# A per-token table laid out as head, rank, key instead of key, head, rank, ahead of a turn on TensorE

### Which function is being tuned?

```python
sim1 = jnp.einsum('bthd,hkd->bthk', q[..., 0, :], keys[:, :, 0, :])   # 32 keys a head
sim2 = jnp.einsum('bthd,hkd->bthk', q[..., 1, :], keys[:, :, 1, :])
s1, i1 = jax.lax.top_k(sim1, K)                                      # K = 8
s2, i2 = jax.lax.top_k(sim2, K)
all_sc = (s1[..., :, None] + s2[..., None, :]).reshape(b, t, H, K * K)
fs, pk = jax.lax.top_k(all_sc, K)
...
hidden = jax.nn.gelu(jnp.einsum('btd,bthkd->bthk', xn, wd), approximate=False)
hidden = hidden * jax.nn.relu(fs)
return jnp.einsum('bthk,bthkd->btd', hidden, wu)
```

### What was edited?

The element of head `h`, rank `r` and key `b` of a token's table moves from place `b*64 + h*8 + r` to place `(h*8 + r)*32 + b`. VectorE's sum and threshold passes go through the table in the new order, and the weights of the turn become every 32nd element, starting at key `b`.

```diff
@@ l0_turn_scored (TensorE)
                     for t in range(TB):
                         ins = mm(bank[6 + c % 2][t * RANKS:(t + 1) * RANKS, k * P:(k + 1) * P],
-                                 scored[:, t, b * RANKS:(b + 1) * RANKS], ident, start=True, stop=True)
+                                 scored[:, t].rearrange("p (n b) -> p b n", b=NKEYS)[:, b], ident,
+                                 start=True, stop=True)
                 ins.then_inc(s.l0_mT_ps, 1)
@@ l0_scored (VectorE)
-                g = scored[:, t].rearrange("p (b h r) -> p h b r", h=PH, r=TOPK)
-                tt(g, bc(tp[:, :, 0, :], 2, NKEYS), bc(sm[:, :, 1, :], 3, TOPK), ALU.add).then_inc(s.l0_sum, 1)
+                g = scored[:, t].rearrange("p (h r b) -> p h r b", h=PH, r=TOPK)
+                tt(g, bc(tp[:, :, 0, :], 3, NKEYS), bc(sm[:, :, 1, :], 2, TOPK), ALU.add).then_inc(s.l0_sum, 1)
                 v.wait_ge(s.l0_sum, i * TB + (t + 1))
                 for h in range(PH):
                     ins = stt(g[:, h], g[:, h], tau[:, t * PH + h:t * PH + h + 1], g[:, h], ALU.is_ge, ALU.mult)
                 ins.then_inc(s.l0_mask, 1)
```

### What does the profiler show before the change?

The page is one execution under the profiler, slowest core; times in us unless marked ns, Lnnn a source line. Parts: engine busy times, 40 slices in busy tenths (PEclk is TensorE's granted clock), DMA queues, the critical chain, the costliest instruction groups (busy, mean ns, idle before and its releaser), DMA issues.

```text
span 1378.0 us, 54315 instructions
## 1 busy us (share of the span) xinstructions
PE 1098.7 (80%) x23560; PEld 776.8 (56%) x23561; DVE 908.0 (66%) x3456; ACT 577.5 (42%) x1205; POOL 108.7 (8%) x125
## 2 busy tenths in 40 slices
PE   1677688888888887879797978788888888667996
PEld 1455555656565656565656565656565555334885
DVE  2677786868676777677777677686777763341553
ACT  1243344454535362727171717171726252322442
POOL 1000000000000000000000000000000000053775
PEclk9678899999989998989898989998999889755998
DMA  9200000000000000000000000000000000511332
GB/s 257 78 3 6 3 7 6 7 6 7 7 6 2 11 2 11 2 11 2 12 2 11 2 8 5 7 6 7 6 7 6 7 6 7 188 39 43 49 49 28
DMA packets 33549, 32.13 MB, mean 23 GB/s; under 512 B 4016, under 2 KB 28368, under 8 KB 33072
## 3 DMA queue, kind: packets, MB, share of 16 engines
q1 hardware_dynamic: 23584, 17.52, 4.5%
q0 software_dynamic: 7456, 9.46, 3.5%
q10 hardware_dynamic: 2288, 1.85, 0.5%
HBM read 17.80 MB, written 11.48 MB: 21 GB/s over the span
## 4 chain that ended last, share of the span: by engine, by line
PE 55%; ACT 15%; DVE 13%; issue 9%; POOL 4%; ACTq 1%; DMA 1%; POOLq 0%; DVEq 0%
PE banks L648 11%; PE banks L611 7%; PE banks L631 7%; PE banks L501 6%; ACT split L777 4%; PE banks L454 3%; POOL out_dram L377 3%; ACT scoredT L777 3%; PE banks L479 3%; DVE hid L1119 2%; PE banks L549 2%; ACT QT L777 2%; PE banks L456 2%; ACT KT L777 2%; PE banks L540 2%
## 5 line engine op out<-in xcount | busy, mean ns | idle before, releaser
L1187 DVE TENSOR_REDUCE smax<-banks 128x6 f32<-128x768 f32 x128 | 120.8, 956 | 89.9 <-PE banks L458 89.9
L648 PE MATMUL banks<-up,hid 32*64 32x128 f32 x4096 | 146.7, 311 | 35.7 <-DVE hid L1119 35.6
L648 PEld LDWEIGHTS banks<-up,hid 32*64 32x64 f32 x4096 | 143.1, 159 | 39.5 <-issue 39.5
L777 ACT ACTIVATE scoredT<-banks 128x512 f32<-128x512 f32 x128 | 135.3, 1060 | 68.5 <-PE banks L611 68.5
L611 PE MATMUL banks<-cst,scored 128*64 128x128 f32 x2048 | 143.6, 284 | 10.0 <-DVE scored L1103 9.4
L611 PEld LDWEIGHTS banks<-cst,scored 128*64 128x64 f32 x2048 | 112.7, 140 | 59.2 <-issue 36.8
L501 PE MATMUL banks<-pT,vaug 128*32 128x256 f32 (+1 forms) x1024 | 117.2, 353 | 26.5 <-ACT pT L901 26.5
L777 ACT ACTIVATE nmT<-banks 128x256 bf16<-128x256 bf16 x16 | 6.2, 385 | 313.4 <-PE banks L465 313.4
L901 ACT ACTIVATE pT<-banks 128x768 f32<-128x768 f32 x128 | 103.5, 808 | 78.0 <-PE banks L487 77.9
L631 PE MATMUL banks<-scoredT,chosenT 64*32 64x32 f32 x8192 | 103.4, 203 | 40.7 <-issue 36.3
L362 POOL DMA_INDIRECT xsorted<-scoredT,dest_u x31 | 30.2, 974 | 1196.4 <-DVE dest_u L1249 1187.2
(11 more groups left out here) (198 smaller groups left out, 1873.8 us busy)
## 6 DMA issues: line engine op xcount, KB each, us to landing
xs<-xsorted SPq DMA_DIRECT2D x39, 65.0 KB
xsorted<-hid POOLq DMA_DIRECT2D x5, 455.0 KB, 7.5
up<-in_L_ffn_expert_up POOLq DMA_DIRECT2D x4, 512.0 KB, 16.6
xn1rows<-xn SPq DMA_DIRECT2D x16, 128.0 KB, 1.8
out_dram<-xall SPq DMA_DIRECT2D x16, 128.0 KB, 2.2
scored<-in_L_ffn_w SPq DMA_DIRECT2D x1, 2048.0 KB, 10.4
xall<-in_L_attn_hidden_states SPq DMA_DIRECT2D x3, 640.0 KB, 32.9
chosenT<-in_shape_constants SPq DMA_DIRECT2D x1, 1024.0 KB, 20.0
```

Source lines behind the costliest of these rows:

```text
L648: ins = mm(bank[4 + r][r % 2 * GROUP:(r % 2 + 1) * GROUP, 0:D], hid[r * NKEYS:(r + 1) * NKEYS, c, k * GROUP:(k + 1) * GROUP], up[r * NKEYS ...
L777: return act.activation(o, i_, ACT.Copy)
L1187: v.reduce_max(smax3[:, c], banks[:, b:b + 2, 0:384].rearrange("p e (n k) -> p e n k", n=3), axis=AX_X).then_inc(s.l1_max, 1)
```

### How long did it take before?

| what | value |
|---|---|
| median of 3 runs | 1376.82 us (1373.2 to 1379.31) |
| profiled execution, its own time | 1379.84 us |
| profiled execution, span | 1378.0 us |
| granted TensorE clock, mean | 0.886 of full speed |
| TensorE matmul / weight load busy | 1098.7 us (80%) / 776.8 us (56%) |
| VectorE busy | 908.0 us (66%) |
| ScalarE busy | 577.5 us (42%) |
| GpSimd busy | 108.7 us (8%) |

### What was expected?

The prediction took TensorE to bound the stretch of the turns: 94 fills at 0.26 us more add 24 us, or 43 us at 0.90 ns per column, against 1377 us without slowdown. It forecast 1402 us, range 1379 to 1438.

### What happened to the run time?

Slower: a run takes 1.1% more time than it did.

| what | before | after |
|---|---|---|
| median | 1375.01 us (1367.95 to 1379.31, 4 runs) | 1389.79 us (1388.5 to 1390.1, 4 runs) |
| span of the profiled execution | 1378.0 us | 1386.7 us |
| its mean granted TensorE clock | 0.886 | 0.900 |
| TensorE matmul / weight load busy | 1098.7 / 776.8 us | 1111.1 / 800.2 us |
| VectorE busy | 908.0 us | 907.6 us |

The ratio is 1.0111 with a 95% interval of 1.0066 to 1.0156: slower by 15 us, between 9 and 21. The two profiled executions differ by 8.7 us only, because that of before, 1379.84 us, was one of the longer ones of its kernel, and that of after, 1388.5 us, the shortest. All instruction counts of the engines are as before.

What follows compares the result with a forecast made beforehand.

Steps and rivals of the forecast that it cites:

- VectorE gains nothing: VectorE's masking pass: runs of eight cost no penalty, 1.05 ns per further element, so contiguous writing has none to remove.
- TensorE bounds the stretch: At the turn, L611: 7% of the chain, about 96 us, or 94 of the 128 fills at 1.02 us.
- a doubling of the load: Turn's weight load at 128-byte steps: if loads double, a fill gains 8 x 32 ns = 0.26 us, 94 fills 24 us.
- A 64-column load weighs 32 ns: Turn's weight load, from L575's 160 ns against 128 ns: 64 further columns cost 32 ns, so loads aren't hidden.
- 94 of the 128 fills push the end: Turn's fills at L611 on the chain: 94 longer fills cost 24 us if loads double, 43 us at 0.90 ns per column.
- its dearest case: Turn's weight load: each column pays 0.90 ns, so a fill gains 0.46 us and 94 fills 43 us.
- The strongest way to no slowdown: TensorE's weight load: one rate at any step, or hidden under the other half's matmul; 1377 us; within 0.5% had chance 0.17.

### Why was the prediction right in sign and range, and what in its sum was off?

The main cause of the slowdown is TensorE's weight load of columns that lie 128 bytes apart. One load of 64 columns takes a median of 222 instead of 137 ns, the 16 instructions of a fill take 1.29 instead of 1.09 us, and the kernel goes from 1375.01 to 1389.79 us (ratio 1.0111, 1.0066 to 1.0156). With neighbouring columns loaded again and everything else of the change kept, the ratio to the kernel before was 1.0018 (0.9982 to 1.0054); with the far columns alone and the table in its old order it was 1.0110 (1.0032 to 1.0188).

**VectorE gains nothing: right.** The sum and threshold passes take 2288 and 480 ns in both orders. VectorE's share of the chain rose from 13% to 16%, but not through the new order: it was 13% with the new order and neighbouring columns, and 15% with the old order and far columns.

**TensorE bounds the stretch, and the load becomes dearer: right, but dearer than thought.** The prediction took ScalarE's writes as its guide: 0.90 ns more per element at 128-byte steps, or a doubling of the load. For 64 columns these are 58 and 32 ns; TensorE's load grew by 85 ns, 1.3 ns each.

**A 64-column load weighs 32 ns, is not hidden, and doubling it costs a fill 0.26 us: this step failed in its mechanism.** It compared 160 ns per matmul with 128 weight columns (another matmul of the kernel, line L575) with 128 ns for 64 (the turn, L611). Both were means over runs too short for that: in the trace's records at 2.4 GHz the four matmuls of L575 start 213 or 214, then 111 or 112 ns apart, and those of one half in L611 start 160 ns apart at first and then every 109 ns. So with 128 weight columns instead of 64 the pace differs by 2 to 3 ns, not by 32. The next load starts within 3 ns of the matmul before it and runs while that one does; only the start of a run shows it. The Trainium skill (TensorE: Matmul & The Clock Gate, Back-to-back issue gap) says that the spacing in a stream of loads and matmuls is set by both of them, pipelined; that the pace of the turn rises from 109 to 127 ns with a slower load, as told next, agrees.

With far columns the load no longer fits in the pace of the matmuls: the first gap grows from 160 to 232 ns and the later ones from 109 to 127. That gives (232 - 160) + 6 x (127 - 109) = 180 ns, and with the last matmul, 18 ns longer, about the 0.20 us that a fill grew. So the load grew by far more than the estimated 32 ns, and most of that was hidden; that 8 x 32 ns came near 0.20 us is luck. From which length on a load shows is open: the loads of 128 neighbouring columns in L575 take 186 to 192 ns and leave the pace at 112 ns, while the turn's, 222 ns, slow theirs to 127. In the turn two halves load by turns, in L575 one load has the whole array, and no run tried a half alone.

The fills that ran with the clock at its lower level fit this. The timeline (start, length in us) of such a fill before:

```profile
146.06 1.96 PE L611 MATMUL banks<-cst,scored 128*64 128x128 f32 x16
```

Busy time of L611 by windows of before (window: length, PE busy, PEld busy, granted clock, DMA share, GB/s); a granted clock of 0.50 is 1.2 GHz and 1.00 is 2.4 GHz. The first window is this fill, the second a usual one:

```profile
146.10:148.00 1.90, 1.90 (x16) 1.52 (x16) 0.50 0.00 0
549.00:550.00 1.00, 1.00 (x16) 0.81 (x16) 1.00 0.00 0
```

Such a fill in the timeline of after:

```profile
126.98 1.98 PE L611 MATMUL banks<-cst,scored 128*64 128x128 f32 x16 [0.71 <-DVE scored L1104]
```

And the windows of after, again this fill and a usual one:

```profile
127.00:128.90 1.90, 1.90 (x16) 1.56 (x16) 0.50 0.00 0
564.10:565.30 1.20, 1.20 (x16) 1.07 (x16) 1.00 0.02 7
```

At 1.2 GHz the matmuls of a half follow each other every 213 ns in both kernels behind the first gap, and the fill grows by 0.02 us only: the same far columns stay hidden under a slower matmul.

**94 of the 128 fills push the end, 0.26 us each, 24 us: the price was too high, and the number is shown for 80.** Behind the fifth and sixth fill of a round the extra goes into TensorE's wait for `pT`, which ScalarE has ready late for its split copies (0.56 us before and 0.38 after, behind the fifth). Behind the first four and the seventh the distance to the next fill grows by 0.16 to 0.21 us. Five fills in 16 rounds are 80, and their 0.93 us a round make 14.9 us as an estimate from the medians, about the measured 15 (between 9 and 21). Whether the eighth pushes the next round isn't shown; with it there would be 96. The prediction had said that fills beside the split copies absorb some, and subtracted nothing for them by name; its 94 of 128 came from the share of the chain and left out about as many as do absorb. At the measured 0.19 us its 94 fills would have made about 18 us. The upper end of its range, 1438 us, stands in no sum: its dearest case gave 1377 + 43 = 1420 us.

**The strongest way to no slowdown: in part it exists.** It was that weight columns come at one rate at any step, or that the slower load hides under the other half's matmul. The first was refuted from 16 bytes on, while the 8-byte step cost nothing. The Trainium skill (Advanced Engine Details and Errata, SBUF Cachelines) states 16-byte lines, of which each needs at least two hits to absorb the memory's latency; the loads of 138 ns at 8 bytes and 209 at 16 agree. As to the second, the slower load does hide in part, but the records don't tell under which half's matmul, since the two run within some 10 to 30 ns of each other; L575, which has no second half, shows that none is needed. At 2.4 GHz it hides in part only: the pace is 127 instead of 109 ns.

The granted clock doesn't explain the slowdown: the profiled execution's mean was 0.886 before and 0.900 after, higher in the slower kernel.

### What carries over to other kernels?

Lay a float32 tile that TensorE loads as weights so that neighbouring columns are at most 8 bytes apart (16 cost as much time as 128 here, and 12 was not tried), and leave the broken order to an engine that doesn't pay for it, as VectorE here, whose passes took the same time in runs of eight elements as contiguous. Before pricing a slower load, read the pace of matmuls from their starts in the middle of a run and not as length over count: what a slower load costs is by how much it stretches that pace and the first gap, not what its own record grows by (18 and 72 ns here, against 85). Then look for the places where the engine waits for another one anyway, since there the extra is absorbed.

### What did the runs show of the hardware that was not expected?

- A load of 64 float32 columns takes 137 ns contiguous, 138 ns at 8 bytes, 209 ns at 16 and 222 ns at 128. Why 128 bytes cost 13 ns more than 16 was not tried.
- At the granted clock of 1.2 GHz the far step costs the load next to nothing: in the two fills that each trace has wholly at that clock, a load behind the first of each half took 229 ns on the mean contiguous and 227 ns at 128 bytes. Only the first gap was longer, 273 and 294 ns against 249 and 269.
- A load of 128 weight columns is hidden behind the first gap of a run too: the records of L575 show loads of 186 to 192 ns at a pace of 111 to 112 ns.
